# Quadrant innermost in the small matmuls of self-attention, and a new statement order on three engines

### Which function is being tuned?

```python
qkv = sn_dense(batch, W_qkv, u_qkv, sigma_qkv)        # x @ (sigma_param / sigma * W)
q, k, v = jnp.split(qkv, 3, axis=-1)
...
att = jnp.einsum('bhqd,bhkd->bhqk', q, k) * scale
att = jnp.where(causal[None, None] == 0, big_neg, att)
att = jax.nn.softmax(att, axis=-1)
x = jnp.einsum('bhqk,bhkd->bhqd', att, v)
x = x.transpose(0, 2, 1, 3).reshape(b, n, d)
x = sn_dense(x, W_proj, u_proj, sigma_proj)
...
x = _layernorm(x + _L0_attn_ref(x, ...), axis=-1)
```

### Which lines change?

The loops over the four quadrants (`j`) become the innermost ones in `values`, for the value matmuls and for the sums, so that all value matmuls come ahead of all sums. TensorE turns the probabilities ahead of the projection of the pair before. ScalarE copies the values ahead of the queries, and its step now ends with the copy of the turned probabilities of the pair ahead, where it began with that of its own. VectorE takes `moments` and `aggregate` ahead of `spread` and `invert`, respectively.

```diff
@@ -455,16 +455,16 @@
                 pe.wait_ge(v_spread, 2 * (n.t + 1))
                 wait(pe, resid_done, n.t)
 
-                for j in range(4):
-                    quad = slice(32 * j, 32 * j + 32)
-                    for b in range(2):
-                        for e in range(2):
-                            nc.tensor.matmul(pv_ps[quad, SEQ * b:SEQ * b + SEQ],
+                for b in range(2):
+                    for e in range(2):
+                        for j in range(4):
+                            nc.tensor.matmul(pv_ps[32 * j:32 * j + 32, SEQ * b:SEQ * b + SEQ],
                                              v_blocks[n.slot][:, b, j, 2 * e:2 * e + 2, :].rearrange("p c r -> p (c r)"),
                                              probs_t[:, 2 * j + e, SEQ * b:SEQ * b + SEQ], start=(e == 0),
                                              stop=(e == 1), skip_group_check=True)
-                    for e in range(2):
-                        last = nc.tensor.matmul(sums_ps[quad, :],
+                for e in range(2):
+                    for j in range(4):
+                        last = nc.tensor.matmul(sums_ps[32 * j:32 * j + 32, :],
                                                 ones_blocks[:, 2 * e:2 * e + 2, :].rearrange("p c r -> p (c r)"),
                                                 probs_t[:, 2 * j + e, :], start=(e == 0), stop=(e == 1),
                                                 skip_group_check=True)
@@ -472,8 +472,8 @@
 
             def step(s):
                 scores(s.at(1))
+                turn(s)
                 project(s.at(-1))
-                turn(s)
                 qkv(s.at(1))
                 values(s)
             steps(pe, step, -3, PAIRS + 3, **LOOP)
@@ -516,10 +516,10 @@
                 nc.scalar.activation(probs[n.slot][:, :, :], probs[n.slot][:, :, :], ACT.Exp).then_inc(exp_done, 1)
 
             def step(s):
-                turn_copy(s)
+                v_copy(s.at(1))
                 q_copy(s.at(2))
-                v_copy(s.at(1))
                 exps(s.at(1))
+                turn_copy(s.at(1))
             steps(act, step, -3, PAIRS + 3, **LOOP)
 
         @block.gpsimd
@@ -622,10 +622,10 @@
                 tops(s.at(1))
                 residual(s.at(-1))
                 shift(s.at(1))
+                moments(s.at(-1))
                 spread(s.at(2))
-                moments(s.at(-1))
+                aggregate(s.at(-1))
                 invert(s)
-                aggregate(s.at(-1))
                 scale_heads(s)
                 norm(s.at(-1))
             steps(dve, step, -3, PAIRS + 3, **LOOP)
```

### What does the profiler show before the change?

The page is one execution under the profiler, slowest core; times in us unless marked ns, Lnnn a source line. Parts: engine busy times, 40 slices in busy tenths (PEclk is TensorE's granted clock), DMA queues, the critical chain, the costliest instruction groups (busy, mean ns, idle before and its releaser), DMA issues.

```text
span 2049.6 us, 58686 instructions
## 1 busy us (share of the span) xinstructions
PE 1879.8 (92%) x14762; PEld 1421.4 (69%) x14762; DVE 1754.1 (86%) x7783; ACT 1382.4 (67%) x4166; POOL 1246.2 (61%) x2011
## 2 busy tenths in 40 slices
PE   5999999987999999999999999999999999999972
PEld 3777777765777777777776777777777777777741
DVE  5777777762499999999999999999999999999998
ACT  2444444435788887877877777887787877778842
POOL 3111111113578877787777787777777777777863
PEclk9999999997999999999999999999999999999975
DMA  4111111100001100011101011011001110001000
GB/s 106 32 31 31 30 29 29 30 22 7 12 22 26 26 23 21 20 30 27 28 23 28 24 27 28 25 25 26 25 23 28 27 26 26 22 24 27 20 23 18
DMA packets 111868, 55.19 MB, mean 27 GB/s; under 512 B 72177, under 2 KB 103281, under 8 KB 111685
## 3 DMA queue, kind: packets, MB, share of 16 engines
q0 software_dynamic: 40960, 27.78, 5.6%
q1 hardware_dynamic: 70726, 25.73, 4.8%
HBM read 222.83 MB, written 4.19 MB: 111 GB/s over the span
## 4 chain that ended last, share of the span: by engine, by line
PE 47%; DVE 14%; issue 9%; ACT 5%; DVEq 1%; POOL 1%; DMA 0%; ACTq 0%; SPq 0%; POOLq 0%
PE bank L859 8%; PE bank L843 8%; PE bank L895 8%; PE bank L877 7%; PE bank L886 7%; PE bank L869 4%; DVE prod L1414 3%; DVE key_y L1323 2%; DVE best_y L1314 2%; ACT xprobs L1021 2%; DVE prod L1384 2%; PE bank L854 2%; PE bank L826 1%; DVE ntop L1204 1%; PE bank L921 1%
## 5 line engine op out<-in xcount | busy, mean ns | idle before, releaser
L1163 POOL DMA_INDIRECT rows<-in_table,index x512 | 533.0, 1041 | 170.0 <-issue 159.2
L1021 ACT ACTIVATE xprobs<-bank,ntop 128x128 f32<-128x128 f32 x1024 | 359.3, 364 | 36.0 <-DVE ntop L1204 36.0
L1150 POOL TENSOR_TENSOR xprobs<-xprobs,xinv 128x512 f32<-128x512 f32 x256 | 266.4, 1041 | 111.0 <-DVE xinv L1212 104.8
L843 PEld LDWEIGHTS bank<-kv_t,fold_a 128*128 128x128 f32 x2048 | 261.6, 194 | 78.6 <-issue 41.0
L895 PE MATMUL bank<-fold_g,ex_t 128*128 128x512 f32 x512 | 274.7, 619 | 43.2 <-DVE key_y L1323 29.2
L859 PE MATMUL bank<-kv_t,xq_t 128*128 128x128 f32 x2048 | 299.6, 290 | 0.0
L843 PE MATMUL bank<-kv_t,fold_a 128*128 128x128 f32 x2048 | 279.5, 280 | 2.0 <-ACT xq_t L1011 1.6
L859 PEld LDWEIGHTS bank<-kv_t,xq_t 128*128 128x128 f32 x2048 | 250.5, 193 | 31.1 <-issue 0.9
L877 PE MATMUL bank<-xprobs_t,kv 128*128 128x512 f32 x512 | 262.8, 595 | 0.0
L532 POOL TENSOR_TENSOR var_eps<-mv,eps_t 128x1 f32<-128x1 f32 x64 | 12.3, 192 | 388.4 <-DVE mv L599 388.4
L1403 DVE SCALAR_TENSOR_TENSOR bank<-rows,lin_g,bank 128x256 f32<-128x256 f32 x512 | 246.3, 481 | 0.5
(11 more groups left out here) (165 smaller groups left out, 4113.5 us busy)
## 6 DMA issues: line engine op xcount, KB each, us to landing
x_t<-in_xT SPq DMA_DIRECT2D x128, 64.0 KB, 2.0
rows<-in_table,index POOLq DMA_INDIRECT x512
x_row<-in_x SPq DMA_DIRECT2D x64, 64.0 KB, 1.8
c_row<-in_ctx SPq DMA_DIRECT2D x128, 32.0 KB, 2.1
result<-result SPq DMA_DIRECT2D x64, 64.0 KB, 1.5
factors<-in_wq_t SPq DMA_DIRECT2D x1, 512.0 KB, 4.9
factors<-in_wk_t SPq DMA_DIRECT2D x1, 512.0 KB, 6.2
factors<-in_wv_t SPq DMA_DIRECT2D x1, 512.0 KB, 7.4
```

The costliest lines, as they stand in the source:

```text
L843: last = nc.tensor.matmul(q_ps[:, h * P:(h + 1) * P], fold_a[:, 4 * c + h, :], x_tokens, start=True, stop=True)
L1021: nc.scalar.activation(probs[u % 2][:, i, :], scores_ps[u % 2][:, i * P:(i + 1) * P], ACT.Exp, bias=ntop[u % 2][:, i:i + 1], accum_out=tot ...
L1150: nc.gpsimd.tensor_tensor(probs[u % 2][:, :, :], probs[u % 2][:, :, :], inv[u % 2][:, :].rearrange("p (i k) -> p i k", k=1).broadcast_to([ ...
L1163: nc.gpsimd.indirect_dma_start(out=rows[n.slot][:, h, :], out_offset=None, in_=table, in_offset=bass.IndirectOffsetOnAxis(ap=index[n.slot] ...
```

### How long did it take before?

| what | value |
|---|---|
| median of 3 runs | 2049.09 us (2048.98 to 2050.9) |
| profiled execution, its own time | 2051.35 us |
| span of the profile | 2049.6 us |
| mean granted TensorE clock | 0.972 of full speed |
| busy share of the span | TensorE matmul 92%, VectorE 86%, ScalarE 67%, GpSimd 61% |
| 50 to 400 us (self-attention): busy in 350 us | TensorE 318.09, weight load 261.39, VectorE 266.16, ScalarE 144.24, GpSimd 39.37 |
| granted clock, 50 to 400 us | 1.00 |

### What did the forecast say?

Neither engine bound alone: TensorE and VectorE hand work back and forth in self-attention. Removing 1.5 us of waits less 0.35 us saves 1.15 us per pair, over 61 pairs 70 us: 2049 - 70 = 1979 us, 8 in 10 between 1958 and 2010.

### Faster or slower?

| | median us | range |
|---|---|---|
| before | 2049.99 | 2048.98 to 2052.2 |
| after | 1978.18 | 1977.46 to 1978.57 |

What follows compares the result with a forecast made beforehand.

Steps and rivals of the forecast that it cites:

- four quadrants overlap: Self-attention, values and sums on TensorE: overlapping quadrants cut 2.43 us to about 1.1 us per pair, 1.3 us less.
- the aggregation ahead of the reciprocal: VectorE's order in self-attention: `aggregate` ahead of the 0.96 us reciprocal hides GpSimd's work, removing the 0.80 us `rstd` wait.
- 0.35 us per pair would be lost again: Self-attention: residual waiting for the projection, and keys waiting for both ScalarE copies, keep 0.35 us of the 1.5 us.
- turning ahead of projecting: TensorE's order in self-attention: takes the wait for the scaled heads off TensorE; no size of its own given.
- the period falls by 1.15 us: Self-attention period per pair: falls to about 5.4 us, 1.15 us less, over some 61 of 64 pairs, 70 us.
- without overlapping quadrants the reordering would gain 25 to 35 us: Fallback case in self-attention: if the four quadrants do not overlap, only the reordering gains, some 25 to 35 us.
- The fear that TensorE, less busy, would lose its clock: Self-attention, slower case: TensorE's 4.7 us per pair grows 1.7 times to 8.0 us, kernel about 2135 us; slower 0.04.
- VectorE's need at 5.1 us: VectorE in self-attention: without its waits for `rstd` and the sums, 6.6 - 1.5 = 5.1 us per pair.

### Why was the prediction right, and which of its terms were off?

The prediction gave 1979 us; 1978.18 us was measured, 0.9646 of before (0.9633 to 0.9659).

**The main cause.** In self-attention TensorE and VectorE hand each pair back and forth, and both loops became shorter: the value and sum matmuls of a pair take TensorE 1.10 us instead of 2.50 us, and VectorE no longer waits 0.80 us per pair for `rstd`, the factor of the norm that GpSimd computes. The mean period of a pair fell from 6.44 to 5.34 us, over 63 periods 69 us of a span that became 73.5 us shorter. Neither half is enough: with only the quadrants made innermost the kernel took 1998 us against 2051 us before, with only the three statement orders 2008 us. VectorE's order is what carries the second half: with it put back alone, all else changed, the kernel took 1996 us. VectorE's order alone gave 2045 us, since the wait for `rstd` only turned into a longer one for the sums (1.16 us per pair, 0.72 before); added to the quadrant order it brought 31 us more (1967 us).

**Step by step.**

- That four quadrants overlap, so that values and sums take 0.47 + 0.38 + 0.25 = 1.1 us, one quadrant's two runs of weight loads and an allowance for filling the array: right, 1.10 us measured. The terms read 0.42 us from the first value load to the first sum load, 0.40 us of sum loads, and 0.28 us from the last load to the last matmul's end. The rule of the Trainium skill, "TensorEngine Tiling (Array Packing)", section "Tiling Modes", that different tiles can load weights and multiply in parallel, agrees with the trace: 32 value records of 222 ns each cover 0.65 us, and their weight loads cover 0.49 us, 15 ns each, where on one quadrant alone eight covered 0.47 us, 59 ns each.
- That the aggregation ahead of the reciprocal hides GpSimd's work: right. In the step from 250 to 255 us the statistics are ready at 254.04 us and `rstd` at 254.94 us, ahead of the norm at 255.12 us. Taking VectorE's order back out of the changed kernel brought the whole wait back, and 1996 us.
- That 0.35 us per pair would be lost again: right in size and nearly in kind. VectorE idled 0.26 us per pair for ScalarE's copies and 0.12 us ahead of the residual (6.5 us in 54, of which the profile puts 0.7 us down to the projection). The prediction named both: that the keys wait for both copies, and that the residual waits for a projection behind the transposes. What it did not draw from this is that the first part was a choice of the change: with ScalarE's order put back, so that the queries are copied ahead of the values again, the kernel took 1959 us, 19 us less.
- That turning ahead of projecting takes TensorE's wait for the scaled heads away: true of the wait (30.9 us in 46 pairs before, one wait of 1.7 us in 54 after), but of little use here. The freed time went into an idle stretch of TensorE ahead of the scores, which wait for the keys: 0.94 us per pair (49.0 us in 52), none before. With ScalarE's old order, turning first took 1959 us and projecting first 1967 us, 4 us apart by the traces and 7 us by the medians. Where values are long more is at stake: with the quadrant outermost, adding TensorE's and ScalarE's orders to VectorE's took 2045 us to 2008 us. Which of those two orders brought it was not run.
- That the period falls by 1.15 us, from 6.6 to about 5.4 us, over 61 pairs: the 6.6 us were the longer of two alternating steps between two reciprocals (6.60 and 6.38 us; the loop's body holds two steps). In the middle of the stage the period was 6.49 us before and 5.43 us after, 1.06 us less. That is 63 us over 60 periods; another 5.5 us came from the last three, where before the change TensorE ran at a lower granted clock (0.57 from 454.6 to 458.6 us). So 1.15 x 61 = 70 us came near the measured 69 us partly by luck: a fall per pair that was too large stood in for a gain at the loop's end that had not been seen.
- That without overlapping quadrants the reordering would gain 25 to 35 us: too low, 43 us measured with the three orders and the quadrant outermost.
- The fear that TensorE, less busy, would lose its clock did not come true: from 100 to 350 us it was busy 82% of the time and the granted clock was 1.00, its full level of 2.4 GHz. The price that the prediction gave to a loss, 1.7 times, is that of before's last pair: eight value records covered 1.03 us at 454.60 us and 0.61 us at 448.27 us, at full clock.

TensorE's busy time and clock in that stretch of after (columns: window, its length, then busy us of TensorE, weight load, VectorE, ScalarE, GpSimd; granted clock; DMA share; GB/s):

```profile
100.00:350.00 250.00, 204.80 (x3969) 156.04 (x3971) 229.84 (x415) 128.43 (x231) 34.07 (x92) 1.00 0.15 36
```

VectorE is busy 92% of it. Its own work all but sets the period now: with ScalarE's old order, where it hardly waits for any engine, the period was 5.05 us in the mean and 5.10 us in the middle. The prediction had put VectorE's need at 5.1 us, taken from the long step of 6.6 us; from the 6.49 us of the middle the same sum gives 5.0 us.

### What carries over to other kernels?

When two engines hand work back and forth, price both loops and take the longer: a wait that the profile shows on one engine is worth little while the other's loop is as long (7 us for VectorE's order alone), and much once that is short (31 us). Matmuls that fill only a quadrant of 32 output partitions should go round the quadrants. In this kernel one quadrant's own run was then the price of all four: 0.49 us for 32 weight loads against 0.47 us for 8, and 0.40 us for 16 against 0.38 us for 4. After such a gain look again at each of the other orders: of the three here ScalarE's cost 19 us, and what showed it was putting it back alone. A period read from one step can be the longer of two; take the mean of many, and look at the loop's end by itself.

### What did the runs show of the hardware that was not expected?

- ScalarE's copies of the queries (one of 0.28 us) and of the values (two of 0.27 us) took 0.74 us in one order and 0.88 us in the other. After the copy of the queries the next instruction began 0.17 or 0.18 us after its start, after each copy of the values 0.28 to 0.30 us. To the start of the exponential both orders took the same time (0.76 and 0.77 us), so the order cost ScalarE nothing and VectorE the wait.
- From the end of the last copy to VectorE's start on the keys it was 0.26 us when the queries came last, and 0.03 us when the values did (251.26 to 251.29 us, in the kernel with the quadrant order and VectorE's order alone). In the code the wait for the queries is the second of four in front of the keys, that for the values the third; whether that is why was not tried.
- TensorE's weight loads pause 0.21 us between the mask matmuls on the whole array and the scores on tiles of 32x64, and 0.39 us between the scores and the transposes when nothing else holds these up. Before the change they also paused 0.20 us between the sums on tiles of 128x32 and the mask matmuls, and not at all between the matmul groups of queries, keys and values, which all use the whole array. The matmul records themselves show no such gap. The Trainium skill, "TensorEngine Tiling (Array Packing)", section "Tiling Modes", says that a change of tiling mode drains the engine. The rows agree with that, but no run here told it apart from another cause.
